# A group norm with a circular depthwise convolution: two DMA queues, another layout and another order of work

### What is the reference?

```python
def reference(x, L0_conv_weight, L0_conv_bias):   # x: (32, 384, 56, 56)
    def _L0_conv_ref(x, weight, bias):             # weight: (384, 1, 56, 1)
        x_cat = jnp.concatenate([x, x[:, :, :-1, :]], axis=2)
        out = jax.lax.conv_general_dilated(x_cat, weight, window_strides=(1, 1), padding='VALID',
            dimension_numbers=('NCHW', 'OIHW', 'NCHW'), feature_group_count=x.shape[1])
        return out + bias[None, :, None, None]
    def _gn(v, G=32, eps=1e-5):
        B_, C_, H_, W_ = v.shape
        g = v.reshape(B_, G, C_ // G, H_, W_)
        m = jnp.mean(g, axis=(2, 3, 4), keepdims=True)
        s = jnp.var(g, axis=(2, 3, 4), keepdims=True)
        return ((g - m) / jnp.sqrt(s + eps)).reshape(v.shape)
    return x + _L0_conv_ref(_gn(x), L0_conv_weight, L0_conv_bias)
```

### What was edited?

Transfers go over two queues: SyncE's has the loads of units 0 to 2 and all stores, ScalarE's has the constants and the loads of units 3 to 7, which stand at places of ScalarE's program. Units 1 to 7 lie channel by channel on a partition, not batch by batch, in the input, the input buffers and the output; the normalized buffers stay batch by batch. The output of a pass of these units is stored in two halves of six channels (in the last pass six, four and two), each as soon as its channels are done; a pass of unit 0 is stored whole. The last unit is convolved in one pass and not in three. Units 0 to 4 are padded to 128 rows in the input, units 5 to 7 have 112; before, all had 128. Every small chain has buffers of its own, KEEP is 6, not 7, and three extra matmuls ahead of pass 2 are gone. All tables of places and of engines are new. Among them, the channels that ScalarE and GpSimd take were 8, 7, 8, 5, 7, 5, 4, 4, 6, 3, 6 in the passes of before, and are 12, 8, 6, 6, 4, 7, 3, 0, 1; VectorE takes the others.

```diff
+CH = CG // HALVES
...
 XS = 6
 NS = 2
-RS = 4
 BANKS = 6
-KEEP = 7
+KEEP = 6
 FIRST_PARTS = 4
 PART = UNIT // FIRST_PARTS
-STEP_CUTS = {0: (0, BH, BP)}
-PASS_CUTS = {0: (0, BH, BP), UNITS - 1: (0, BH, BH + BH // 2, BP)}
-def cut(cuts):
-    return [(u, b0, b1) for u in range(UNITS) for b0, b1 in itertools.pairwise(cuts.get(u, (0, BP)))]
-STEPS = cut(STEP_CUTS)
-PASSES = cut(PASS_CUTS)
+BY_BATCH = (0,)
+WIDE = (0, 1, 2, 3, 4)
+SP_LOADS = 3
+STEPS = ((0, 0, BH), (0, BH, BP), *((u, 0, BP) for u in range(1, UNITS)))
+PASSES = STEPS
+RS = len(STEPS)
+STORE_CUTS = {0: (0, CG), 1: (0, CG), len(PASSES) - 1: (0, CH, 10, CG)}
+STORES = tuple((i, c0, c1) for i in range(len(PASSES))
+               for c0, c1 in itertools.pairwise(STORE_CUTS.get(i, (0, CH, CG))))
+BEFORE = (-1, 0)
...
-WARM_H = 37
-WARMERS = {(2, 0): 3}
...
+ACT_LOADS = {
+    (0, 0): ((3, 0),),
+    (0, 4): ((4, 1),),
+    (0, 7): ((3, 1),),
+    (0, 9): ((4, 0),),
+    (1, 1): ((5, 0),),
+    (1, 2): ((5, 1),),
+    (3, 0): ((6, 0),),
+    (3, 1): ((6, 1),),
+    (4, 1): ((7, 0),),
+    (5, 0): ((7, 1),),
+}
...
+def half_of_store(i, c0):
+    return PASSES[i][1] // BH if PASSES[i][0] in BY_BATCH else c0 // CH
...
         def half_of(n, h):
-            return x_rows[:, n % XS, h * FREE:(h + 1) * FREE]
-        def batch_of(tile, s, b):
-            return tile[:, s, b * ROW:(b + 1) * ROW]
-        def channel_of(tile, s, i, c):
-            _, b0, b1 = PASSES[i]
-            return tile[:, s, :].rearrange("k (b c w) -> k b c w", b=BP, c=CG)[:, b0:b1, c, :]
+            return slice(h * FREE, (h + 1) * FREE)
+        def batch_of_xn(n, b):
+            return xn[:, n % NS, b * ROW:(b + 1) * ROW].rearrange("k (c w) -> k c w", c=CG)
+        def batch_of_x(n, b):
+            if n in BY_BATCH:
+                return xt[:, n % XS, b * ROW:(b + 1) * ROW].rearrange("k (c w) -> k c w", c=CG)
+            return xt[:, n % XS, :].rearrange("k (c b w) -> k c b w", c=CG, b=BP)[:, :, b, :]
+        def xn_cell(i, c):
+            u, b0, b1 = PASSES[i]
+            return xn[:, u % NS, :].rearrange("k (b c w) -> k b c w", b=BP, c=CG)[:, b0:b1, c, :]
         def x_cell(i, c):
-            return channel_of(xt, PASSES[i][0] % XS, i, c)
+            u, b0, b1 = PASSES[i]
+            if u in BY_BATCH:
+                return xt[:, u % XS, :].rearrange("k (b c w) -> k b c w", b=BP, c=CG)[:, b0:b1, c, :]
+            return xt[:, u % XS, :].rearrange("k (c b w) -> k c b w", c=CG, b=BP)[:, c, b0:b1, :]
...
         def stored(n, h):
-            return 16 * sum(u in range(n % XS, n + 1, XS) and b0 < (h + 1) * BH and b1 > h * BH for u, b0, b1 in PASSES)
+            return 16 * sum(PASSES[i][0] in range(n % XS, n + 1, XS) and half_of_store(i, c0) == h
+                            for i, c0, _ in STORES)
+        def source(n, part):
+            return x_wide[n, :, part] if n in WIDE else x_rest[n - len(WIDE), :, part]
+        def place(n, part):
+            return x_rows[:, n % XS, part] if n in WIDE else xt[:, n % XS, part]
         block = ctx.enter_context(nc.Block())
         @block.sync
         def _(sp):
+            def load_first(q):
+                part = slice(q * PART, (q + 1) * PART)
+                sp.dma_start(place(0, part), source(0, part)).then_inc(first_loaded[q], 16)
             def load(n):
                 for h in range(HALVES):
-                    if n >= XS:
-                        sp.wait_ge(out_stored[n % XS][h], stored(n - XS, h))
-                    sp.dma_start(half_of(n, h), x[n, :, h * FREE:(h + 1) * FREE]).then_inc(x_loaded[n % XS][h], 16)
-            def load_first(q):
-                part = slice(q * PART, (q + 1) * PART)
-                sp.dma_start(x_rows[:, 0, part], x[0, :, part]).then_inc(first_loaded[q], 16)
-            def store(i):
+                    sp.dma_start(place(n, half_of(n, h)), source(n, half_of(n, h))).then_inc(x_loaded[n % XS][h], 16)
+            def store(i, c0, c1):
                 u, b0, b1 = PASSES[i]
-                sp.wait_ge(dve_taken, through(dve_channels, i, CG))
-                sp.wait_ge(pool_added, through(act_channels, i, CG))
-                for b in range(b0, b1, BH):
-                    part = slice(b * ROW, min(b + BH, b1) * ROW)
-                    sp.dma_start(out[u, :, part], xt[:, u % XS, part]).then_inc(out_stored[u % XS][b // BH], 16)
-            sp.dma_start(picks, row_picks).then_inc(picks_loaded, 16)
-            sp.dma_start(shifted, shifted_taps).then_inc(shifted_loaded, 16)
-            sp.dma_start(bias_and_sides[:], columns).then_inc(columns_loaded, 16)
+                if u in BY_BATCH:
+                    part = slice(b0 * ROW, b1 * ROW)
+                else:
+                    part = slice(c0 * BP * W, c1 * BP * W)
+                sp.wait_ge(dve_taken, through(dve_channels, i, c1 - 1))
+                sp.wait_ge(pool_added, through(act_channels, i, c1 - 1))
+                sp.dma_start(out[u, :, part], xt[:, u % XS, part]
+                             ).then_inc(out_stored[u % XS][half_of_store(i, c0)], 16)
             for q in range(FIRST_PARTS):
                 load_first(q)
-            for n in range(1, XS - 1):
+            for n in range(1, SP_LOADS):
                 load(n)
-            store(0)
-            load(XS - 1)
-            store(1)
-            for i in range(2, len(PASSES)):
-                n = PASSES[i][0] - 1 + XS
-                if n < UNITS:
-                    load(n)
-                store(i)
+            for i, c0, c1 in STORES:
+                store(i, c0, c1)
...
                     n, k = at[0] // STATS, at[0] % STATS
-                    b = k // STATS_PER_BATCH
+                    b, s = divmod(k, STATS_PER_BATCH) if n in BY_BATCH else (k % BP, k // BP)
                     if n == 0 and k % (STATS // FIRST_PARTS) == 0:
                         dve.wait_ge(first_loaded[k // (STATS // FIRST_PARTS)], 16)
                     elif n and k % (STATS // HALVES) == 0:
-                        dve.wait_ge(x_loaded[n % XS][b // BH], loaded(n))
+                        dve.wait_ge(x_loaded[n % XS][k // (STATS // HALVES)], loaded(n))
                     j = step_of(n, b)
-                    first, last = STEPS[j][1] * STATS_PER_BATCH, STEPS[j][2] * STATS_PER_BATCH
-                    row = batch_of(xt, n % XS, b)
-                    s = k % STATS_PER_BATCH
-                    ins = nc.vector.bn_stats(st[:, j % RS, k - first, :], row[:, s * STATS_ROW:(s + 1) * STATS_ROW])
+                    cell = batch_of_x(n, b)[:, s * CH:(s + 1) * CH, :]
+                    ins = nc.vector.bn_stats(st[:, j, (b - STEPS[j][1]) * STATS_PER_BATCH + s, :], cell)
                     at[0] += 1
-                    if k + 1 == last:
+                    if b + 1 == STEPS[j][2] and s + 1 == STATS_PER_BATCH:
...
-            stats_until(STATS)
+            stats_until(STATS // 2)
+            lay_out(DVE_LANE)
+            stats_until(STATS * 3 // 4)
             add_vars(0)
             invert(0)
-            lay_out(DVE_LANE)
             stats_until(STATS_FIRST)
             normalize(batches_due("dve", BEFORE))
             for i in range(len(PASSES)):
-                begun, channels = at[0], dve_channels(i)
                 for c in range(CG):
                     for j in steps_due("add_vars", (i, c)):
                         add_vars(j)
                     for j in steps_due("invert", (i, c)):
                         invert(j)
                     normalize(batches_due("dve", (i, c)))
-                    if c in channels:
-                        k = channels.index(c) + 1
-                        stats_until(begun + -(-k * (STATS_BY[i] - begun) // len(channels)))
+                    stats_until(STATS_BY[i][c])
+                    if c in dve_channels(i):
...
+            def load(n, h):
+                if n >= XS:
+                    act.wait_ge(out_stored[n % XS][h], stored(n - XS, h))
+                act.dma_start(place(n, half_of(n, h)), source(n, half_of(n, h))).then_inc(x_loaded[n % XS][h], 16)
+            act.dma_start(picks, row_picks).then_inc(picks_loaded, 16)
+            act.dma_start(shifted, shifted_taps).then_inc(shifted_loaded, 16)
+            act.dma_start(bias_and_sides[:], columns).then_inc(columns_loaded, 16)
...
+                    for n, h in ACT_LOADS.get((i, c), ()):
+                        load(n, h)
...
-                for _ in range(WARMERS.get((i, c), 0)):
-                    nc.tensor.matmul(conv[(i * CG + c) % BANKS][:, 0:WARM_H * CG], avg[:], taps[:, 0, 0:WARM_H, :],
-                                     start=True, stop=True)
...
-    xs = np.pad(xs.reshape(UNITS, P, UNIT), ((0, 0), (0, ROWS - P), (0, 0)))
+    xs = np.ascontiguousarray(xs).reshape(UNITS, P, BP, CG, W)
+    xs = np.stack([(xs[u] if u in BY_BATCH else xs[u].transpose(0, 2, 1, 3)).reshape(P, UNIT) for u in range(UNITS)])
+    wide = np.pad(xs[:len(WIDE)], ((0, 0), (0, ROWS - P), (0, 0)))
+    rest = np.ascontiguousarray(xs[len(WIDE):])
```

(89 more changed lines are left out.)

### What does the profiler show before the change?

How to read it: one execution, slowest core, us unless ns; L and a number is a source line. 1 busy time by engine, 2 the same in 40 slices (tenths; PEclk the granted TensorE clock), 3 DMA queues, 4 the chain that set the end, 5 groups by cost and what they waited for, 6 DMA issues and landing times.

```text
span 139.2 us, 1421 instructions; the slowest of 8 cores (136.1 to 139.2 us)
## 1 busy us (share of the span) xinstructions
PE 113.8 (82%) x338; PEld 85.8 (62%) x338; DVE 99.6 (72%) x240; ACT 75.0 (54%) x134; POOL 86.0 (62%) x157
## 2 busy tenths in 40 slices
PE   0992918959979996999999599279999998999930
PEld 0532317959938764765867447134888886999930
DVE  0247869999699899999959980299998556454400
ACT  4482050484494498298595927812675674422230
POOL 0000160699697699889899597603897898542240
PEclk9999999996899999999999959955999999998555
DMA  4899999999999999999999999999999999999724
GB/s 54 186 276 326 300 340 346 337 336 321 327 334 337 350 192 351 244 346 204 324 244 346 402 209 235 256 349 406 361 346 331 355 336 368 358 371 334 239 90 159
DMA packets 5043, 41.51 MB, mean 298 GB/s; under 512 B 716, under 2 KB 828, under 8 KB 1564
## 3 DMA queue, kind: packets, MB, share of 16 engines
q1 hardware_dynamic: 5036, 41.44, 93.4%
HBM read 22.17 MB, written 19.27 MB: 298 GB/s over the span
## 4 chain that ended last, share of the span: by engine, by line
DMA 43%; PE 32%; POOL 8%; DVE 7%; SPq 3%; issue 2%; ACT 2%; POOLq 0%
PE conv L632 31%; DMA out<-xt 25%; DMA xt<-x 18%; DVE st L452 5%; POOL xt L416 3%; POOL xn L409 3%; SPq L336 2%; DVE xt L488 1%; DVE xn L465 1%; ACT kept L564 1%; ACT xn L548 1%; PE p_var L612 0%; POOLq L176 0%; POOL newt L397 0%; POOL newt L396 0%
## 5 line engine op out<-in xcount | busy, mean ns | idle before, releaser
L632 PE MATMUL conv<-xn,taps 112*112 112x448 f32 (+2 forms) x264 | 96.9, 524 | 10.1 <-DVE xt L488 5.2
L632 PEld LDWEIGHTS conv<-xn,taps 112*112 112x112 f32 x264 | 73.1, 324 | 26.6 <-issue 9.3
L416 POOL TENSOR_TENSOR xt<-xt,kept 112x448 f32<-112x448 f32 (+2 forms) x63 | 54.7, 886 | 20.3 <-ACT kept L564 19.8
L452 DVE BATCH_NORM_STATS2 st<-xt 112x6 f32<-112x336 f32 x128 | 56.0, 495 | 13.6 <-DMA xt<-x 13.6
L564 ACT ACTIVATE kept<-conv,bias_and_sides 112x448 f32<-112x448 f32 (+2 forms) x63 | 32.3, 526 | 32.7 <-PE conv L632 32.1
L488 DVE SCALAR_TENSOR_TENSOR xt<-conv,bias_and_sides,xt 112x448 f32<-112x448 f32 (+2 forms) x69 | 37.9, 550 | 12.2 <-PE conv L632 10.3
L548 ACT ACTIVATE xn<-xt,shift,rstd 112x672 f32<-112x672 f32 x39 | 35.2, 939 | 7.9 <-POOL shift L399 7.9
L409 POOL TENSOR_SCALAR xn<-xt,rstd,shift 112x672 f32<-112x672 f32 x18 | 16.7, 931 | 0.3
L597 PE MATMUL conv<-xn 56*112 56x384 f32 x14 | 9.9, 871 | 3.5 <-DMA xn<-shifted_taps 3.5
L382 POOL TENSOR_TENSOR dev<-st,nmean 112x32 f32<-112x32 f32 (+1 forms) x9 | 2.4, 269 | 14.7 <-ACT nmean L534 14.5
L603 PEld LDWEIGHTS p_mean<-msum,avg_dev 112*112 112x112 f32 x18 | 3.1, 201 | 9.6 <-issue 4.7
(11 more groups left out here) (23 smaller groups left out, 25.1 us busy)
## 6 DMA issues: line engine op xcount, KB each, us to landing
xt<-x SPq DMA_DIRECT2D x14, 1344.0 KB, 22.9
out<-xt SPq DMA_DIRECT2D x15, 1176.0 KB, 16.0
xt<-x SPq DMA_DIRECT2D x4, 672.0 KB, 9.3
out<-xt SPq DMA_DIRECT2D x2, 588.0 KB, 6.7
xn<-shifted_taps SPq DMA_DIRECT2D x1, 84.0 KB
xn<-row_picks SPq DMA_DIRECT2D x1, 36.8 KB
bias_and_sides<-columns SPq DMA_DIRECT2D x1, 21.9 KB, 2.9
```

Of the source, the lines that this page charges most:

```text
L416: nc.gpsimd.tensor_tensor(cell, cell, kept_of(i, c), ALU.add).then_inc(pool_added, 1)
L452: ins = nc.vector.bn_stats(st[:, j % RS, k - first, :], row[:, s * STATS_ROW:(s + 1) * STATS_ROW])
L632: nc.tensor.matmul(bank(i, c), taps[:, u // PER_GROUP, :, c], channel_of(xn, u % NS, i, c), start=True, stop=True).then_inc(conv_ready, 1)
```

### How long did it take before?

| what | before |
|---|---|
| time, median of 3 runs | 140.64 us (138.95 to 142.35) |
| profiled execution: its own time | 141.24 us |
| its span on the slowest core | 139.2 us (8 cores: 136.1 to 139.2) |
| TensorE matmuls busy | 113.8 us, 82% |
| VectorE, GpSimd, ScalarE busy | 99.6, 86.0, 75.0 us |
| DMA queue's share of 16 engines | 93.4%, 41.44 MB, mean 298 GB/s |
| chain that ended last | DMA 43%, TensorE 32%, GpSimd 8%, VectorE 7% |
| mean granted TensorE clock | 0.910 on the slowest core, 0.923 on each die |

### What was predicted before the run?

In the second half, DMA engines (97 to 101% busy) and TensorE were taken as two close limits. From 140.6 us, -4.7 - 2.2 + 0.8 = -6.1 us gave 134.5 us, 8 in 10 between 129 and 141 us.

### What happened to the run time?

Change in run time: -5.2%.

The kernel after takes 133.05 us (median of 4 runs, 131.96 to 134.06) against 140.40 us for the kernel before beside it. The ratio is 0.9483 with a 95% interval of 0.9351 to 0.9614, so it is 7.3 us faster. In the profiled executions the slowest core's span went from 139.2 to 130.8 us.

What follows compares the result with a forecast made beforehand.

Steps and rivals of the forecast that it cites:

- The last unit in one pass takes 4.7 us off the end of the chain: End of the chain: the last unit's 72 matmuls, 17.2 us in three passes, become 12.6 us; saves 4.7 us.
- Padding is the parallel limit and is not added: Loads of three units: 1.03 MB less padding, 3.0 us of DMA, left out of the sum as the parallel limit.
- The late load of the last unit no longer stands behind stores: 2.2 us: In 80 to 100 us: a quarter of the 8.8 us TensorE lost there comes back, 2.2 us.
- ScalarE's ten loads and VectorE's last two passes add 0.8 us: ScalarE issuing ten loads and VectorE taking nearly all of the last two passes cost 0.8 us.
- The strongest way to slower: loads at places of ScalarE's program that share full DMA engines with stores come late, 144.7 us: Units 5 to 7 arrive later, TensorE loses 8.8 us a second time: 144.7 us; slower by over 2%, chance 0.12.

### Why the time came out as it did, and where the prediction was wrong

The main cause of the 7.3 us is that the transfers, which set the end of the kernel after, are through earlier: 40.48 MB at a mean of 310 GB/s over the slowest core's span in place of 41.51 MB at 298 GB/s. By these figures an estimated 3.5 us come from the bytes and 5 us from the rate, for a span that is 8.4 us shorter. TensorE, which now ends 7 to 13 us before the end, has stopped setting it: with spare matmuls that took it nearly 5 us longer the new kernel was no slower. Runs show two things that hold the rate up. One is that half a pass is stored while the other half is still computed, which the channel-by-channel layout makes one contiguous piece: with the same stores held until the whole pass was done, the new kernel took 138.35 us (ratio to before 0.9922 and not 0.9483, so 6.2 us lost), and the DMA engines fell to a share of 0.08 in one stretch of 4 us. The other is the second queue with its order of transfers: with all of x back in one queue it took 138.59 us (4.5 us by the ratios), and in 50 to 60 us the eight cores moved 251 to 295 GB/s and not 368 to 392, at a DMA share near 1 in both. With the last unit in three passes it took 136.70 us (3.2 us), with the padding back 135.59 us (2.7 us). The four add up to 16.6 us for a gain of 7.3 us, so they overlap: undoing one takes away part of what the others bring. Two parts alone, in the kernel before, gained nothing: one pass for the last unit left it at a ratio of 0.9944, two queues made it 1.0608, and 1.0404 with the loads at the places of the new kernel. What the new tables of places and engines bring by themselves, and the layout without stores by halves, was not tried.

*The last unit in one pass takes 4.7 us off the end of the chain.* This is the step that failed, twice. It was mis-sized: one pass was reckoned as 24 matmuls at the mean of 524 ns of the page's group, 12.6 us. That mean holds overlapping records; 264 x 524 ns is 138 us, where the group is busy for 96.9 us. In the trace after, 44 of these matmuls in a row take 16.75 us, 0.381 us each and 9.1 us a pass, so against the 17.2 us of three passes TensorE's work gets 8.1 us shorter. And it does not come off the end: in the kernel before, one pass alone brought the last matmul over 7 us forward and the time not at all, since the whole unit's store was left over for the end. In the kernel after, spare matmuls that took TensorE nearly 5 us longer cost nothing that can be measured (ratio 0.9455). With the last unit in three passes again, stored pass by pass, the slack was used up and TensorE stood at the end, for 3.2 us.

*Padding is the parallel limit and is not added.* Wrong in place, right in size. The 1.03 MB of three units' padding was worked out as 3.0 us and left out of the sum; put back, it cost 2.7 us at the same mean rate of 310 GB/s, and moved the last matmul by about 6 us as well.

*The late load of the last unit no longer stands behind stores: 2.2 us.* The queue does matter, but not by this path, and the size was low: with one queue in the old order the new kernel loses 4.5 us by the ratios, while its last matmul stays where it was (116.6 to 121.4 us against 117.9 to 121.2). What one queue delays is above all stores: those of unit 1 are issued at 66.93 us and not at 56.40 and 62.48, behind a load that waits up to 13.7 us for a store to land. The Trainium skill's page "DMA: Bandwidth & Descriptors", section "Issuing engines are not separate DMA queues", says that transfers from different engines run on the same 16 DMA engines and interleave, and that several issuing engines save only the time to initiate them. Over a whole span this case agrees: the old kernel with two queues moved 283 and 287 GB/s, with one 298. In the new kernel it does not: two queues with their order of transfers meant 310 GB/s and one queue cost 4.5 us, with a store that need not stand behind a load that waits, and a higher rate in the middle. How much of the 4.5 us is which was not separated.

*ScalarE's ten loads and VectorE's last two passes add 0.8 us.* No run tried this by itself. ScalarE's issues take mostly 0.32 to 0.36 us each in the trace after, and from 100 us on TensorE waits for nothing there.

*The strongest way to slower: loads at places of ScalarE's program that share full DMA engines with stores come late, 144.7 us.* The new kernel escapes it, but the mechanism is real: the old kernel with the loads of units 5 to 7 on ScalarE's queue took 148.71 us, its last load 19.14 us where the same load took 10.3 us in one queue.

What the prediction did not have at all: that loads of x start at 0.74 us and not behind the constants at 2.00 us (212 GB/s against 178 in the first 10 us, as a mean of the eight cores, 0.3 MB or about 1 us), that the two slow stretches in the middle get a higher rate at the same DMA share, and that storing by halves matters. So the total, 134.5 us against 133.05, came out near by luck, through terms that were wrong one by one.

### What carries over to other kernels?

When the DMA engines are busy throughout, count the bytes and look for the stretches where they have too little to work on, before counting matmuls: here a part that freed a compute engine paid only where its output could leave while the rest was still computed. Lay data out so that a finished part is one contiguous store. A queue of their own for late loads paid here only in the new kernel, with stores by halves and new places; in the old one it delayed the urgent load. Take the pace of pipelined instructions from a run of them in the chain (44 in 16.75 us), not from the mean duration of one.

### What was not expected of the hardware?

A busy share near 1 does not mean a full rate: in the kernel before, 80 to 90 us has a share of 0.95 at 233 GB/s, and 110 to 120 us 1.01 at 356 GB/s. What makes those packets slow was not found, but it goes with the single queue or its order: in 50 to 60 us the three kernels here with all of x in one queue moved 251 to 295 GB/s on their 24 cores (shares of 0.95 to 1.00), the seven with two queues 327 to 392 GB/s on their 56 (0.87 to 1.02). Whether the number of queues does it or the order of loads and stores was not separated, and two queues have slow stretches too: 60 to 70 us in the kernel after, 261 to 309 GB/s at shares of 0.88 to 1.00. The Trainium skill's page "DMA: Bandwidth & Descriptors", section "Specifications", gives about 358 GB/s as the limit of one core's HBM; stretches of 10 us at 372 and 373 GB/s on the slowest core after lie a little above it, as do all eight cores in 50 to 60 us (368 to 392 GB/s), while the whole span of after means 310 GB/s.

At the end of the kernel after, the rate falls to 165 GB/s in 120 to 130 us at a share of 0.53 while the last stores land, so the last microseconds are not at the full rate either.
